# Edge one-hots laid out in pairs, a third of them in two passes built on GpSimd, and a shorter field parse

**Trace summary.** How to read it: one execution, slowest core, us unless ns; L and a number is a source line. 1 busy time by engine, 2 the same in 40 slices (tenths; PEclk the granted TensorE clock), 3 DMA queues, 4 the chain that set the end, 5 groups by cost and what they waited for, 6 DMA issues and landing times. The chain is left out here.

```text
span 5638.1 us, 60012 instructions
## 1 busy us (share of the span) xinstructions
PE 4455.1 (79%) x18694; PEld 3014.8 (53%) x18694; DVE 3873.8 (69%) x4924; ACT 1759.8 (31%) x2097; POOL 2118.8 (38%) x1441
## 2 busy tenths in 40 slices
PE   6888889898898987999999999563444441599999
PEld 3555555555555554555555555242444441377777
DVE  7778776666766666787777777456878886455555
ACT  1212211011100002888888888210000000244444
POOL 3233200000000003999989998321656663000000
PEclk8989999999999998999999999775666665799999
DMA  2222222222211212222222221652000002211121
GB/s 99 76 106 95 101 87 82 71 89 100 79 70 64 74 61 60 56 67 65 67 68 61 68 58 42 205 173 78 9 8 8 9 8 57 79 55 54 49 50 44
DMA packets 218615, 387.66 MB, mean 69 GB/s; under 512 B 92825, under 2 KB 113565, under 8 KB 217501
## 3 DMA queue, kind: packets, MB, share of 16 engines
q1 hardware_dynamic: 188960, 353.26, 20.4%
q0 software_dynamic: 16384, 6.65, 1.3%
q10 hardware_dynamic: 13056, 25.17, 1.2%
HBM read 249.53 MB, written 134.91 MB: 68 GB/s over the span
## 5 line engine op out<-in xcount | busy, mean ns | idle before, releaser
L368 PE MATMUL project_ps_count<-project_hot_lo,project_hot_hi 128*128 128x256 bf16 x4096 | 1030.0, 408 | 255.7 <-DVE project_hot_lo L466 255.7
L931 POOL TENSOR_TENSOR attend_prob_lo<-attend_prob,attend_prob_hi 128x1024 fp32r<-128x1024 f32 x448 | 1066.3, 2403 | 92.3 <-PE attend_ps_o L1062 77.7
L368 PEld LDWEIGHTS project_ps_count<-project_hot_lo,project_hot_hi 128*128 128x128 bf16 x4096 | 437.5, 119 | 743.2 <-DVE project_hot_lo L466 289.8
L1111 DVE CUSTOM_DVE_ANT_0 attend_spill<-attend_ring,attend_bias 128x1024 bf16<-128x1024 f32 x512 | 624.2, 1221 | 274.9 <-PE attend_ring L1000 213.9
L466 DVE TENSOR_TENSOR project_hot_lo<-project_ramp,project_lo 128x2048 bf16<-128x2048 bf16 x512 | 683.3, 1335 | 0.0
L401 PE MATMUL project_ps_conv<-project_v_lo,project_u_hi 128*128 128x512 f32 x1152 | 574.3, 499 | 0.0
L1124 DVE TENSOR_TENSOR attend_arg<-attend_ring,attend_bias 128x1024 f32<-128x1024 f32 x384 | 468.7, 1221 | 21.6 <-PE attend_ring L1034 18.7
L1182 ACT ACTIVATE attend_prob_hi<-attend_prob 128x1024 fp32r<-128x1024 f32 x448 | 475.3, 1061 | 15.2 <-PE attend_ps_o L1062 0.6
L401 PE MATMUL project_ps_conv<-project_v_hi,project_u_hi 128*128 128x512 f32 x1152 | 477.7, 415 | 0.1
L305 POOL TENSOR_TENSOR project_results<-project_results 128x2048 fp32r<-128x2048 f32 x16 | 83.3, 5207 | 1045.7 <-ACT project_results L651 1045.7
L1176 ACT ACTIVATE attend_prob<-attend_arg 128x1024 f32<-128x1024 f32 x384 | 405.9, 1058 | 224.0 <-DVE attend_arg L1124 203.0
(11 more groups left out here) (292 smaller groups left out, 8243.0 us busy)
## 6 DMA issues: line engine op xcount, KB each, us to landing
project_v_hi<-v_rows SPq DMA_DIRECT2D x64, 544.0 KB, 3.8
project_v_lo<-v_rows SPq DMA_DIRECT2D x64, 544.0 KB, 4.7
v_rows<-project_v_hi SPq DMA_DIRECT2D x32, 544.0 KB, 2.7
v_rows<-project_v_lo SPq DMA_DIRECT2D x32, 544.0 KB, 3.7
qk_high<-project_results SPq DMA_DIRECT2D x16, 1024.0 KB, 4.0
qk_low<-project_results SPq DMA_DIRECT2D x16, 1024.0 KB, 4.0
attend_q<-qk_high SPq DMA_DIRECT2D x128, 128.0 KB, 2.5
attend_k<-qk_high SPq DMA_DIRECT2D x128, 128.0 KB, 2.8
```

Source lines behind the costliest of these rows:

```text
L368: mm = pe.matmul(ps_count[:], hot_hi[k % HOTS][:, c:c + 2, :, e].rearrange("p q h -> p (q h)"), hot_lo[k % HOTS][:, c:c + 2, :, e].rearran ...
L931: pool.tensor_tensor(prob_lo[r][:], prob[r][:], prob_hi[r][:].bitcast(F32), ALU.subtract).then_inc(l_ready, 1)
L1111: dve.tensor_tensor_reduce(spill[n % 2][:], buf[:].rearrange("p a b -> p (a b)"), bias[u // B % 2][:, t * P:t * P + N], -1.0, BIG, ALU.add ...
```

**Starting point.**

| | before |
|---|---|
| median of 3 runs | 5633.63 us |
| the profiled execution's own time | 5639.85 us |
| its span | 5638.1 us |
| TensorE, matmuls | 4455.1 us busy (79%) |
| VectorE | 3873.8 us busy (69%) |
| GpSimd | 2118.8 us busy (38%) |
| the counting matmuls (4096) | 1030.0 us busy, 255.7 us idle before them, ended by VectorE's one-hots |
| the one-hots of 128 bins (512) | 683.3 us busy, 1335 ns each |
| the one-hots of 64 bins (512) | 409.0 us busy, 799 ns each |
| GpSimd idle before its lowering of results | 1045.7 us |

**Reference program.**

```python
# three projections, for W in (Wq, Wk, Wv)
y = conv3x3(x, W)                                  # (8, 256, 32, 32)
y = (y - mean(y)) * rsqrt(var(y) + EPS) * g + b    # over one image
y = gelu(y)
...
# the edges, sorted and counted for the graph attention later
src, dst = edge_index                              # 2 x 1,048,576, int32, values below 65,536
e_max = segment_max(e, dst, num_segments=M)        # M = 8 * 1024 = 8,192 nodes
denom = segment_sum(exp(e - e_max[dst]), dst, num_segments=M)
```

**Modification.** The inner run of a VectorE one-hot is two edges instead of four, so TensorE reads every second element. In passes two and three the third block of each group is made by GpSimd, with 32 small `tensor_scalar` instructions per block (one per edge column and field) into two buffers of its own that lie unit-strided for TensorE; for this it first copies the fields to float. The result that GpSimd lowers each period moves behind four of its blocks. The field parse goes from eleven instructions to eight, and it waits until GpSimd has copied the previous fields.

```diff
-    SUB, RUN, HOTS = 16, 4, 4
+    SUB, RUN, HOTS = 16, 2, 4
+    BY_POOL = ((), (2,), (2,))
+    POOL_HOTS = 2
     PER_GROUP = (2, 3, 3)
...
+                def to_floats(p, q):
+                    reach(pool, parsed, q + 1)
+                    pool.sem_inc(waited, 1)
+                    if p == 0:
+                        pool.sem_inc(floats, 1)
+                        return
+                    for to, of in ((hi_f, hi), (lo_f, lo_i)):
+                        op = pool.tensor_copy(
+                            to[:].rearrange("p (g e) -> p g e", e=SUB),
+                            of[:].rearrange("p (g k e) -> p g k e", g=GROUPS, e=SUB)[:, :, BY_POOL[p][0], :])
+                    op.then_inc(floats, 1)
+
+                def one_hot(p, b, g):
+                    n = blocks(POOL_GROUP, p, b) + g
+                    reach(pool, floats, B * p + b + 1)
+                    reach(pool, pool_counted, n + 1 - POOL_HOTS)
+                    pool.sem_inc(waited, 1)
+                    for e in range(SUB):
+                        col = slice(g * SUB + e, g * SUB + e + 1)
+                        pool.tensor_scalar(pool_hi[g % POOL_HOTS][:, e, :], ramp_line[:, 0:HI], hi_f[:, col], None,
+                                           ALU.is_equal)
+                        op = pool.tensor_scalar(pool_lo[g % POOL_HOTS][:, e, :], ramp_line[:], lo_f[:, col], None,
+                                                ALU.is_equal)
+                    op.then_inc(pool_hot, 1)
...
-                    if not (first and p == 0) and not (p == 2 and not first):
-                        lower_y(q - 1, 1 - i)
+                    to_floats(p, q)
+                    for g in range(GROUPS):
+                        if g == 4 and not (first and p == 0) and not (p == 2 and not first):
+                            lower_y(q - 1, 1 - i)
+                        if BY_POOL[p]:
+                            one_hot(p, b, g)
...
-                def count(n, k):
-                    reach(pe, hot, n + 1)
+                def count(p, b, g, k):
+                    if k in BY_POOL[p]:
+                        reach(pe, pool_hot, blocks(POOL_GROUP, p, b) + g + 1)
+                        left, right = pool_hi[g % POOL_HOTS], pool_lo[g % POOL_HOTS]
+                        for c in range(0, SUB, 2):
+                            mm = pe.matmul(ps_count[:], left[:, c:c + 2, :].rearrange("p q h -> p (q h)"),
+                                           right[:, c:c + 2, :].rearrange("p q l -> p (q l)"),
+                                           start=False, stop=False, skip_group_check=True)
+                        mm.then_inc(pool_counted, 1)
+                        return
...
                 def parse(p, q):
                     reach(dve, edges_in, 32 * q + 32)
+                    reach(dve, floats, q)
...
-                    dve.tensor_scalar(m_src[:, w], src[:, w], float(M - 1), -1.0, ALU.is_lt, ALU.mult
-                                      ).then_inc(fields, 1)
                     dve.tensor_scalar(m_dst[:, w], dst[:, w], float(M), -1.0, ALU.is_lt, ALU.mult).then_inc(fields, 1)
-                    dve.tensor_scalar(pen[:, w], src[:, w], float(M - 1), float(HI), ALU.is_lt, ALU.mult
-                                      ).then_inc(fields, 1)
-                    dve.tensor_scalar(key_i[:, w], src[:, w], NODE_BITS, KEY_BASE, ALU.logical_shift_left,
-                                      ALU.bitwise_or).then_inc(fields, 1)
-                    reach(dve, fields, 6 * q + 6)
-                    dve.tensor_tensor(m_dst[:, w], m_src[:, w], m_dst[:, w], ALU.bitwise_and).then_inc(masks, 1)
-                    dve.tensor_tensor(key_i[:, w], key_i[:, w], dst[:, w], ALU.bitwise_or).then_inc(masks, 1)
-                    dve.tensor_tensor(hi[:, w], hi_i[:, w], pen[:, w], ALU.add).then_inc(masks, 1)
+                    dve.scalar_tensor_tensor(key_i[:, w], src[:, w], NODE_BITS, dst[:, w], ALU.logical_shift_left,
+                                             ALU.bitwise_or).then_inc(fields, 1)
+                    reach(dve, fields, 4 * q + 4)
+                    dve.scalar_tensor_tensor(real[:, w], src[:, w], float(M - 1), m_dst[:, w], ALU.is_lt, ALU.mult
+                                             ).then_inc(masks, 1)
                     dve.tensor_copy(lo[:, w], lo_i[:, w]).then_inc(masks, 1)
...
-                    dve.tensor_tensor(key_out[:, w].bitcast(I32), key_i[:, w], m_dst[:, w], ALU.bitwise_and
-                                      ).then_inc(parsed, 1)
+                    dve.scalar_tensor_tensor(hi[:, w], real[:, w], -float(HI), hi_i[:, w], ALU.mult, ALU.add)
+                    dve.scalar_tensor_tensor(key_out[:, w].bitcast(I32), key_i[:, w], KEY_BASE, real[:, w],
+                                             ALU.bitwise_or, ALU.bitwise_and).then_inc(parsed, 1)
+                    reach(dve, parsed, q + 1)
```

More of the change, by code:

```diff
@@ L77, in project_and_sort @@
     WIDEST = max(WIDTH)
+    DVE_GROUP = [n - len(k) for n, k in zip(PER_GROUP, BY_POOL)]
     NODE_BITS = M.bit_length() - 1
@@ L109, in project_and_sort @@
         hi_i, lo_i, key_i = (s.sb(n, [P, WIDEST], I32) for n in ("hi_i", "lo_i", "key_i"))
-        m_src, m_dst, pen = (s.sb(n, [P, WIDEST], I32) for n in ("m_src", "m_dst", "pen"))
+        m_dst, real = (s.sb(n, [P, WIDEST], I32) for n in ("m_dst", "real"))
         key_out = s.sb("key_out", [P, WIDEST])
@@ L116, in project_and_sort @@
         hot_lo = [s.sb(f"hot_lo{i}", [P, SUB // RUN, P, RUN], BF16) for i in range(HOTS)]
+        ramp_line = s.sb("ramp_line", [P, P], BF16)
+        hi_f, lo_f = (s.sb(n, [P, GROUPS * SUB]) for n in ("hi_f", "lo_f"))
+        pool_hi = [s.sb(f"pool_hi{i}", [P, SUB, HI], BF16) for i in range(POOL_HOTS)]
+        pool_lo = [s.sb(f"pool_lo{i}", [P, SUB, P], BF16) for i in range(POOL_HOTS)]
         zero = s.sb("zero", [P, P], BF16)
@@ L144, in project_and_sort @@
         fields, masks, parsed, keys_stored = (s.sem(n) for n in ("fields", "masks", "parsed", "keys_stored"))
+        floats, pool_hot, pool_counted, lined = (
+            s.sem(n) for n in ("floats", "pool_hot", "pool_counted", "lined"))
         hot, counted, all_counted, kept = s.sem("hot"), s.sem("counted"), s.sem("all_counted"), s.sem("kept")
@@ L154, in reach, with blocks @@
                     eng.sem_inc(waited, 1)
-        def blocks(p, b):
-            return GROUPS * (B * sum(PER_GROUP[:p]) + PER_GROUP[p] * b)
+        def blocks(per, p, b):
+            return GROUPS * (B * sum(per[:p]) + per[p] * b)
+        POOL_GROUP = [len(k) for k in BY_POOL]
         def passes(eng, period):
@@ L278, in _ @@
                 pool.iota(ramp_i[:], [[1, P]], base=0, channel_multiplier=0).then_inc(ramped, 1)
+                pool.wait_ge(ramped, 1)
+                pool.tensor_copy(ramp_line[:], ramp_i[:]).then_inc(lined, 1)
+                pool.wait_ge(lined, 1)
                 def form(b, idx):
@@ L361, in over_partitions @@
                                   ).then_inc(spread_out, 1)
-                def count(n, k):
-                    reach(pe, hot, n + 1)
+                def count(p, b, g, k):
[8 more added lines that the diff above has]
+                        return
+                    at = DVE_GROUP[p] * g + k
+                    reach(pe, hot, blocks(DVE_GROUP, p, b) + at + 1)
                     for c in range(0, SUB // RUN, 2):
                         for e in range(RUN):
-                            mm = pe.matmul(ps_count[:], hot_hi[k % HOTS][:, c:c + 2, :, e].rearrange("p q h -> p (q h)"),
-                                           hot_lo[k % HOTS][:, c:c + 2, :, e].rearrange("p q l -> p (q l)"),
+                            mm = pe.matmul(ps_count[:], hot_hi[at % HOTS][:, c:c + 2, :, e].rearrange("p q h -> p (q h)"),
+                                           hot_lo[at % HOTS][:, c:c + 2, :, e].rearrange("p q l -> p (q l)"),
                                            start=False, stop=False, skip_group_check=True)
@@ L403, in period @@
                                     if n % 6 == 3 and n // 6 < PER_GROUP[p]:
-                                        at = PER_GROUP[p] * g + n // 6
-                                        count(blocks(p, b) + at, at)
+                                        count(p, b, g, n // 6)
                                     n += 1
@@ L455, in parse @@
+                    reach(dve, fields, 4 * q + 4)
+                    dve.scalar_tensor_tensor(real[:, w], src[:, w], float(M - 1), m_dst[:, w], ALU.is_lt, ALU.mult
+                                             ).then_inc(masks, 1)
                     dve.tensor_copy(lo[:, w], lo_i[:, w]).then_inc(masks, 1)
-                    reach(dve, masks, 4 * q + 4)
+                    reach(dve, masks, 2 * q + 2)
                     reach(dve, keys_stored, 16 * q)
-                    dve.tensor_tensor(key_out[:, w].bitcast(I32), key_i[:, w], m_dst[:, w], ALU.bitwise_and
-                                      ).then_inc(parsed, 1)
```

(17 more changed lines are left out.)

**Effect.** The kernel now needs 19.4% more time.

The changed kernel takes 6726.36 us (median of 4, 6718.12 to 6738.9) against 5637.65 us before (median of 4; the 5633.63 us stated for the kernel before is the median of three of these runs): a ratio of 1.194, 95% interval 1.1915 to 1.197, so 1,089 us more. The range of the prediction ended at 5740 us.

The account below looks back on a forecast made before the run. GpSimd, alternating with VectorE, was to bound passes two and three: 79 us per period against 87, times 16 about 130 us, plus 40 us from pass one, 170 us gained; predicted 5465 us, range 5310 to 5740 us.

Parts of the forecast that it names:

- the price of a GpSimd instruction: Passes two and three: 0.12 to 0.19 us each, from a 291 ns copy less 0.1 us start-up; about 5 us per block.
- GpSimd would decide: Passes two and three: with TensorE's group at about 7.7 us, GpSimd sets the pace, a group taking near 8.2 us.
- Taking turns: GpSimd and VectorE alternate: a 1.22 us one-hot lasted 3.56 us behind a 3.00 us GpSimd instruction; VectorE holds 3.5 us per group.
- The counting matmuls: TensorE, 256 columns: 0.21 us blamed on reading every fourth element; every second or unit-strided might allow 0.12 us.
- VectorE slowing on runs of two: Slower side: VectorE slows, group 11 to 12 us, about 5880 us in full; 0.30 for any slower result over 0.2%.
- GpSimd instructions dearer than assumed: Slower side: nearer 0.27 us each, group 11 to 12 us, about 5880 us; 0.30 for any slower result over 0.2%.
- Pass one and the parse: Pass one gains 3 to 6 us in each of eight periods from cheaper counting and shorter parse, 40 us.

**Why the prediction was wrong.**

**The main cause.** In passes two and three GpSimd builds one of the three one-hot blocks of each group with 32 small compares, and it needs 15.8 us for a block: 0.99 us for each pair of a 64-column and a 128-column compare, measured start to start with VectorE idle. A whole group took TensorE 9.8 us before and takes about 7.5 us with the faster matmuls and no block on GpSimd (an image of 67 us less 7 us of stall, over eight groups), so GpSimd sets the pace: 162.6 us per image against 88.5. With GpSimd's blocks given back to VectorE and the rest of the change kept, the kernel took 5218.54 us, 7.4% under the kernel before, instead of 6726.36 us.

**The step that failed: the price of a GpSimd instruction.** The forecast took a 128-column copy (291 ns), subtracted 0.1 us of start-up as hidden by pipelining, and put a compare at 0.12 to 0.19 us, a block at 5 us. It judged rightly that GpSimd would decide once the matmuls were faster, and mis-sized this one term. The compares took 0.41 us for 64 columns and 0.58 us for 128, start to start, 3.2 times as much per block. Two things were wrong in the price.

- The start-up is not hidden. Memsets of one column start every 0.03 us, which suggested it. After a compare of 64 columns the next starts only 0.41 us later, of which 64 columns at 2.5 ns explain 0.16: some 0.25 us per instruction remains, start to start. Two rows of the trace before show what a tiny instruction that reads memory takes, eight columns only, and a third what 1024 columns with two inputs take:

```profile
L910 POOL TENSOR_TENSOR attend_low_two<-attend_low,attend_low_two 128x8 fp32r<-128x8 f32 x64 | 13.2, 206 | 11.6 <-POOL attend_low_two L907 11.6
L907 POOL CAST attend_low_two<-attend_low 128x8 fp32r<-128x8 f32 x64 | 12.5, 195 | 15.8 <-DVE attend_low L1111 15.6 <-issue 0.2
L931 POOL TENSOR_TENSOR attend_prob_lo<-attend_prob,attend_prob_hi 128x1024 fp32r<-128x1024 f32 x448 | 1066.3, 2403 | 92.3 <-PE attend_ps_o L1062 77.7
```

- A column of a compare costs 2.5 ns, near the rate of GpSimd's two-input instructions (2403 ns for 1024 columns before), and not the 0.8 ns of its copies (291 ns for 128 columns, 404 for 256). Why a compare is so much slower than a copy was not tried; the copies also had 4-byte elements and the compares 2-byte ones.

With 0.2 us per instruction and (2403 - 200) / 1024 = 2.15 ns per column, all from rows of the kernel before, a block comes to 32 x 0.2 + 3072 x 0.00215 = 13.0 us. Added up as the forecast did, with 3.5 us of VectorE per group and 13 us per image, an image takes 8 x 16.5 + 13 = 145 us, slower by 58 us than the 87 before. That is said with hindsight: no row of the kernel before holds a GpSimd compare of this kind, and taking the rate of two-input rows for it was a choice. Replacing the 32 compares by two wide ones of the same columns bore both terms out: 2.77 us for 1024 columns and 5.36 us for 2048, 8.3 us start to start for a block, and 5484.44 us in all (one run, 3% under the kernel before). That a compare reads its second value from memory is not the reason: with a constant in its place a pair still took 1.02 us and the kernel 6617.9 us. The page "GPSIMD Engine Reference" of the Trainium skill, in section 4.1, calls GpSimd's one-input work "roughly line-rate"; the one-input compare with a constant shows otherwise here, 2.53 ns per column, where VectorE's two-input one-hot has 0.52 ns (1217 less 683 ns for 1024 columns).

**Taking turns was there, and was the smaller part.** The forecast read from a VectorE one-hot of 1.22 us that lasted 3.56 us beside GpSimd that the two engines wait for each other. With VectorE's one-hots left out of the last two passes, an image of pass two took 141 us instead of 162.6 and the whole 6400.94 us: turns cost 325 us, while the kernel stayed 770 us above the one before. The page "SBUF — State Buffer" of the Trainium skill, section "SBUF: two separate sides", has it that the ports that both engines use are locked for a whole instruction; the trace agrees, with a GpSimd compare of 0.60 us that lasted 2.01 us beside VectorE's one-hots. Many short instructions on the engine that sets the pace fared worst, since each may wait for a long one: with 32 per block the turns cost GpSimd 21 us per image, with two wide ones about 5 us. The wait then moved to VectorE, where one 0.68 us one-hot lasted 4.12 us, and TensorE's idle time before VectorE's counts was 411 us, against 293 us in the kernel without GpSimd's blocks.

**The counting matmuls: right.** The forecast put the length of a counting matmul down to reading every fourth element and guessed 0.12 us for 0.21 us at every second; it is 0.10 us, and the layout is the cause. That one number changed in the kernel before gave 5248.82 us (0.932, 0.9281 to 0.935), 382 us of gain: images of passes two and three went from 88.5 to about 67 us. The 0.12 us itself was a guess that no row supported.

**VectorE slowing on runs of two: did not happen.** Its one-hots keep their medians of 683 and 1217 ns. This was one of two things that the forecast named for the slower side. The other, GpSimd instructions dearer than assumed, is what happened, but it was put at 0.27 us each and they came at a mean of 0.49 us; hence 5880 us at worst where the chip gave 6726.

**Pass one and the parse: right in kind.** The forecast gave the first pass 40 us of gain, and it gained 58 us. Most of that is the layout: with runs of two alone an image of pass one takes 81.4 us instead of 86.6, and 79.4 us with the short parse as well, so 2.0 us per image of that pass go with the parse (means of seven). In pass two the time from the parse's first instruction to the first one-hot is 3.56 us instead of 4.06. The whole times of these two kernels differ by 30 us and their intervals just overlap, so what the parse is worth in all is not settled.

**What to carry to other kernels.**

Before work moves to another engine, price one of its instructions from a row of the same kind there, as a fixed part and a part per column, and take the fixed part in full; here 32 small compares cost about 8 us of fixed time and 8 us of columns per block, where the group had 7.5 us. If an engine's idle time is to be used, compare its pace with that of the stage's slowest engine for one step, not its idle total with the work's total. When parts of a change act on different engines, measure them apart: one number here was worth 7%, and the part beside it cost 27%.

**What the hardware showed that was not expected.**

TensorE's counting matmul of 256 columns took 0.21 us with operands read every fourth 2-byte element and 0.10 us at every second, and unit-strided operands gave no more (medians of 274 ns before every second element and 273 ns for GpSimd's tiles, in the kernel with wide compares).

In the slow passes TensorE was granted less of its clock: 0.72 between 1300 and 1600 us of the changed kernel, 0.94 between 1200 and 1500 us of the kernel before. In the image from 1501 to 1663 us TensorE waited eight times for GpSimd, 80.5 us in all. After the wait of 10.91 us that ended at 1524.15 us the granted clock was 0.50 (1524.2 to 1526.9 us), the level of 1.2 GHz; between 1530 and 1534 us it was 1.00, that of 2.4 GHz, and convolution matmuls started 0.23 us apart. At 0.50 they started 0.43 us apart (3226.47, 3226.90 and 3227.32 us of the same trace). It costs nothing here, since GpSimd sets the time. The kernel with GpSimd's blocks removed shows the same at the start of an image: after 6.99 us of waiting for the first one-hots, until 1020.98 us, the clock was 0.50 from 1021 to 1023.9 us and 1.00 from 1024 us on, so some 3 us of work at half pace, an estimated 1.5 us lost.
